# Norms on another engine, a routing call in two, another order at a stage's end, and selections in other places

## The chip, the cores and the metric

The kernel runs on one core of one Trainium2 chip. The metric is the device time of one execution in microseconds (us), measured over several runs; beside it stands one execution taken by the hardware profiler. The engines are TensorE (PE; its weight loads are listed as PEld), VectorE (DVE), ScalarE (ACT), GpSimd (POOL) and SyncE (SP, which here issues DMAs). Each runs its own list of instructions in order, and they wait for one another by semaphores.

## What is computed

Two layers on `x` of 32 batches x 128 tokens x 128 features, with a context of 32 x 120 x 128. Each layer adds a cross-attention and a mixture of experts to the residual. Cut to what matters:

```
x = x + slots_attention(layernorm(x), ctx)      # 3 rounds: scores, softmax over the slots, GRU cell
x = x + experts0(layernorm(x))                  # 8 experts, top 2, capacity 640 over all tokens
x = x + attention16(layernorm(x), ctx, mask)    # 16 heads of 8
x = x + experts1(layernorm(x))                  # 8 experts, top 2, capacity 20 per batch

layernorm(x) = (x - mean(x)) / sqrt(var(x) + 1e-5)

experts0:  p = softmax(h @ W_router.T + b)          # h: all 4096 tokens in order
           the two best experts of each token; a token's place in an expert's list is
           the number of tokens ahead of it that chose this expert; places from 640 on are dropped
           out[token] = sum over its two experts of p * W_out(relu(W_in(h)))
experts1:  the same, with places counted in each batch alone, 20 places, and biases
```

## The kernel before

Everything lies in on-chip memory as 128 tokens (partitions) x features, batch by batch. Batches are taken in groups of `G = 4`, so there are 8 groups. The order of work on every engine is written out by hand: one function per engine (`sync`, `gpsimd`, `scalar`, `tensor`, `vector`) lists what it does, and waits on named semaphores are the only links.

**First stage (to about 330 us).** The slot attention. Four lanes hold four groups at a time; each group makes three rounds, so there are 24 visits, and a visit is spread over several periods: `period(n)` on each engine does a piece of visits n, n-1, n-2, n-3. Groups 0 to 3 take periods 0 to 11, groups 4 to 7 periods 12 to 23. Ahead of its first visit a group needs a layer norm of the input: `x_stats` (mean and variance, VectorE), `x_power` and `x_norm` (small roots, GpSimd), `x_out` (VectorE writes the normalised group `xh`), `x_turn` (TensorE transposes it). After its third visit it needs `f_turn` (TensorE turns the slots back), `f_add` (VectorE adds them to the residual `xs`), `f_stats` (VectorE), `f_power` (GpSimd), `f_out` (VectorE writes the normalised `hs`), `f_turn2`, `f_keepT`, `f_logits`, `f_keep_logits` (transposes and router logits on TensorE, ScalarE, TensorE, VectorE).

**Routing of the first experts.** `routing(c, ...)` on VectorE, in pieces `first`, `second`, `pick`, `take`, `place`, `rows_of`, `fix`, some 45 small instructions per call. A call takes a range of batches; `CALLS` has five of them. Within a call `ranks` on TensorE counts the tokens ahead, and a scan on VectorE (`tensor_tensor_scan`) carries the counts from one call to the next; it runs over all 8 x 32 columns each time. ScalarE makes the exponentials (`router_exp`). A call ends with `slot_i`, the row of each token in each of its two experts' lists. GpSimd then scatters: one indirect DMA per batch and choice, 64 in all, each writing 128 rows of `hs` into a list in HBM. Scatters begin in period 20 and are written between GpSimd's other pieces. When all have landed, SyncE loads the rows of the first two experts and TensorE starts.

After period 23 the order of the first stage's end is written out: the last visits, the norms and logits of groups 4 to 7, calls 2 to 4, and the 20 units of `keys` (transposes, keys and values of the context for the second attention; TensorE with `keys_out` on ScalarE).

**Experts (to 414), second attention (to about 669).** The attention runs over batches in `STEPS` of -5 to 36, where step n works on batches n+5 down to n-5. In step n VectorE makes maxima, norms and residuals, GpSimd the roots for the norms (`power1`) and masks. The second routing has three calls (`CALLS1`, batches to 16, to 24, to 32), whose pieces stand in steps 21 to 34, the last behind the steps.

**Second experts.** Here rows are not scattered but picked by products: for each batch a selection `sel` (128 tokens x 160 places, a one where a token has a place) is multiplied with `hs` (`dispatch`, one per group). A selection comes from GpSimd for the first `POOLED = 2` groups (`select(b)`, one batch, three instructions), from VectorE for the others (`select(g)`, one group, eight instructions). `dispatch(0)` to `dispatch(2)` stand ahead of the `ranks` of the last call on TensorE, the others behind. GpSimd then builds the gate rows (`gated`, `joined`) for the combination after the experts.

## Time and profile before

| | |
|---|---|
| median of 3 runs | 798.9 us (797.67 to 799.01) |
| profiled execution | 799.22 us, span 797.4 us, mean granted clock 0.930 |
| busy share of the span | TensorE 87%, weight loads 64%, VectorE 63%, GpSimd 51%, ScalarE 50% |
| chain that ended last | TensorE 63%, VectorE 18%, ScalarE 9%, GpSimd 3%, DMA 2%, issue 4% |
| TensorE's busy tenths in 40 equal slices | 8 or 9 in most; 7, 6, 6 and 3 in slices 14 to 17 (259 to 339 us) |

Busy time is the time in which an engine runs an instruction. A stretch's end is set by the chain that ends last in it, not by the busiest engine, so the rows below are read for waits: a row of the timeline gives start, duration, engine, line, operation, what is written from what, and in brackets the idle time before it and what ended it. The granted clock is the share of TensorE's full 2.4 GHz: 1.00 is 2.4 GHz, 0.50 is 1.2 GHz, and a value between is a mean over both. In the rows by stretch each engine has its busy time and, in brackets, its count of instructions; the last three numbers are the granted clock, the DMA share and GB/s.

### The profile page before, as it was taken

To read this page: it belongs to the slowest core of one execution; us is meant where nothing else is said; L and a number is where in the kernel's file an instruction comes from. 1 tells how busy PE (TensorE), PEld (TensorE's weight loads), DVE (VectorE), ACT (ScalarE), POOL (GpSimd) and SP (SyncE) were. 2 spreads that over 40 slices of the span, in tenths; PEclk is the share of its full clock that TensorE was granted. 3 is DMA by queue.
4 is the path that set the end of the run, shared out by engine and by line. 5 is a ranking of instruction groups with operands and counts; after the bars stand their busy time and mean duration, and the time that the engine had idled before them with its cause. 6 is when DMAs were issued, how large, how long until landed. Compare 5 with 4: busy or idle time off the path is not lost.

```text
span 797.4 us, 15777 instructions
## 1 busy us (share of the span) xinstructions
PE 696.3 (87%) x5556; PEld 508.2 (64%) x5556; DVE 502.9 (63%) x1529; ACT 402.4 (50%) x1105; POOL 409.1 (51%) x566
## 2 busy tenths in 40 slices
PE   5899998899888766399975999999999994799997
PEld 3666566556555454288861677777767773678887
DVE  4666779888888883022214678888888867723322
ACT  4778766656665413223340566666666651322232
POOL 6512123311186456810006678888877544699920
PEclk9999999999999957799995899999999997689999
DMA  8200500000011000224421011100000000224534
GB/s 192 59 13 25 198 1 1 0 2 1 2 39 41 23 20 10 56 64 119 132 72 41 23 28 32 27 23 17 13 12 13 6 2 1 79 60 119 142 100 109
DMA packets 58474, 38.21 MB, mean 48 GB/s; under 512 B 9194, under 2 KB 53924, under 8 KB 58404
## 3 DMA queue, kind: packets, MB, share of 16 engines
q1 hardware_dynamic: 52996, 31.60, 14.7%
q0 software_dynamic: 4096, 5.28, 2.4%
q8 instruction: 41, 0.67, 0.3%
q10 hardware_dynamic: 1312, 0.43, 0.3%
q14 instruction: 29, 0.24, 0.1%
HBM read 26.25 MB, written 14.16 MB: 51 GB/s over the span
## 4 chain that ended last, share of the span: by engine, by line
PE 63%; DVE 18%; ACT 9%; issue 4%; POOL 3%; DMA 2%; ACTq 0%; POOLq 0%; DVEq 0%
PE ps L1234 9%; PE ps L1243 9%; PE ps L1306 5%; PE ps L1290 4%; PE ps L1310 4%; PE ps L1281 3%; PE ps L1388 3%; ACT hT L730 3%; PE ps L1061 2%; PE ps L1098 2%; PE ps L1046 2%; PE ps L1442 2%; DVE mxa L1861 2%; POOL rows L505 1%; PE ps L1081 1%
## 5 line engine op out<-in xcount | busy, mean ns | idle before, releaser
L594 POOL DMA_INDIRECT yg<-res,slot_i x64 | 68.8, 1075 | 91.7 <-DMA res<-ye 75.3
L1861 DVE TENSOR_REDUCE mxa<-ps 128x8 f32<-128x960 f32 x64 | 74.1, 1157 | 39.2 <-PE ps L1290 38.9
L901 ACT ACTIVATE pT<-ps 120x1024 f32<-120x1024 f32 x64 | 65.5, 1024 | 59.8 <-PE ps L1310 59.8
L1243 PEld LDWEIGHTS ps<-w,hT 128*128 128x128 f32 x640 | 76.5, 192 | 5.1
L505 POOL DMA_INDIRECT rows<-hs,slot_i x64 | 65.7, 1026 | 22.2 <-issue 17.8
L1243 PE MATMUL ps<-w,hT 128*128 128x128 f32 x640 | 76.6, 275 | 0.0
L1306 PE MATMUL ps<-qT,kb 32*120 32x128 f32 x1024 | 73.6, 282 | 0.8 <-ACT nmr L918 0.8
L1290 PE MATMUL ps<-kb,qT 32*128 32x480 f32 x256 | 72.4, 643 | 0.0
L1306 PEld LDWEIGHTS ps<-qT,kb 32*120 32x120 f32 x1024 | 61.0, 180 | 1.7 <-ACT nmr L918 1.3
L614 POOL TENSOR_SCALAR nmh<-mk 128x480 bf16<-128x480 int32 x32 | 59.5, 1861 | 2.8
L1839 DVE TENSOR_SCALAR hT<-ps 128x320 f32<-128x320 f32 x32 | 15.7, 492 | 61.9 <-PE ps L1234 61.9
L730 ACT ACTIVATE hT<-ps,nb,rc 120x128 f32<-120x128 f32 x96 | 42.5, 458 | 7.5 <-DVE nb L1527 7.5
L869 ACT ACTIVATE hT<-ps,cols 128x320 f32<-128x320 f32 x32 | 16.9, 527 | 53.8 <-PE ps L1234 53.8
L443 POOL TENSOR_TENSOR pw<-cs,eps_rms 128x4 f32<-128x4 f32 x16 | 3.5, 222 | 77.2 <-ACT hT L737 77.2
L1281 PE MATMUL ps<-nmh,ident_bf 128*128 128x480 bf16 x128 | 38.1, 381 | 4.5 <-DVE mxa L1861 4.3
L1310 PE MATMUL ps<-nmr,adds 128*120 128x512 bf16 x128 | 41.1, 403 | 0.0
L1234 PE MATMUL ps<-xe1T,w 128*128 (+1 forms) x128 | 39.8, 457 | 1.2 <-ACT xe1T L950 1.2
L1234 PE MATMUL ps<-rowbuf,w 128*128 128x320 f32 x128 | 39.3, 452 | 0.9 <-ACT rowbuf L861 0.9
L894 ACT ACTIVATE kb<-kT,band 128x120 f32<-128x120 f32 x128 | 40.0, 397 | 0.0
L1290 PEld LDWEIGHTS ps<-kb,qT 32*128 32x128 f32 x256 | 20.0, 191 | 27.0 <-issue 27.0
L1836 DVE TENSOR_SCALAR hT<-ps,cols 128x320 f32<-128x320 f32 x32 | 17.6, 550 | 29.9 <-PE ps L1234 29.3
L909 ACT ACTIVATE xT<-ps 128x384 f32<-128x384 f32 (+2 forms) x38 | 16.7, 439 | 39.0 <-PE ps L1393 26.4
(270 smaller groups left out, 1844.8 us busy)
## 6 DMA issues: line engine op xcount, KB each, us to landing
res<-ye SPq DMA_DIRECT2D x16, 320.0 KB, 2.9
w<-in_L_ffn_W_dram SPq DMA_DIRECT2D x16, 256.0 KB, 3.6
c_s<-in_ctx_dram SPq DMA_DIRECT2D x12, 240.0 KB, 3.7
rows<-ye SPq DMA_DIRECT2D x8, 320.0 KB, 3.8
rowbuf<-rows SPq DMA_DIRECT2D x8, 320.0 KB, 3.9
yb<-res SPq DMA_DIRECT2D x8, 320.0 KB
xs<-in_x_dram SPq DMA_DIRECT2D x8, 256.0 KB, 7.0
w<-L_ffn_experts_inter_dram SPq DMA_DIRECT2D x8, 256.0 KB, 3.2
```

The lines of the kernel that those rows point to most:

```text
L505: pool.indirect_dma_start(out=rows_d, out_offset=bass.IndirectOffsetOnAxis(ap=slot_i[:, k, b:b + 1], axis=0), in_=hs[:, b, :], in_offset=N ...
L594: pool.indirect_dma_start(out=yg[v][:, k, :], out_offset=None, in_=res_d[0], in_offset=bass.IndirectOffsetOnAxis(ap=slot_i[:, k, b:b + 1], ...
L614: pool.tensor_scalar(nmh[b % 4][:, :, :, 2:32], mk[v][:, :].rearrange("p (g t) -> p g t", g=HG).unsqueeze(1).to_broadcast([128, HG, HG, 30 ...
L730: last = act.activation(ex[q % 2][:, b, :], lower(q)[0:M, b * S:(b + 1) * S], ACT.Exp, bias=nb[q % 2][:, b:b + 1], scale=rc[g][0:M, b:b + ...
L901: act.activation(pT[b % 2][0:M, 2 * half:2 * half + 2, :], ps[0:M, 2:4, :], ACT.Exp).then_inc(C["p"], 1)
L1234: last = pe.matmul(bank[2 + 2 * (c % 2) + j][:, 0:CAP0 // 2], w1[s][:, c * 128:(c + 1) * 128], x, start=True, stop=True)
L1243: last = pe.matmul(bank[6 + r // 4][:, (r % 4) * D:(r % 4 + 1) * D], hT[s][:, c, r * 128:(r + 1) * 128], w2[s][:, c, :], start=(c == 0 and ...
L1281: pe.matmul(bank[g % 2][:, 0:HG * M].rearrange("p (j g t) -> p j g t", j=HG, g=HG), ident_bf[:, :], nmh[b % 4][:, 0, :, 2:32].unsqueeze(1) ...
L1290: last = pe.matmul(bank[g % 2][:, 0:HG * M], qT[b % TURNS][rows, :], kb[b % TURNS][rows, :, :].rearrange("p j m -> p (j m)"), start=False, ...
L1306: pe.matmul(bank[2 + g % 2][0:M, j * S:(j + 1) * S], kb[b % TURNS][rows, j, :], qT[b % TURNS][rows, :], start=(j == 0), stop=False)
L1310: last = pe.matmul(bank[2 + g % 2][0:M, :], adds[:, g, :], nmr[b % 2][:, :], start=False, stop=True)
L1861: dve.tensor_reduce(mxa[b % 2][:, 8 * half:8 * half + 8].rearrange("p (g j) -> p g j", g=2), ps[:, 0:2, 0:HG * M].rearrange("p g (j m) -> ...
```

## The change

Six things are altered.

1. The normalisation itself moves from VectorE to ScalarE for `f_out` (all 8 groups) and for `x_out` of groups 4 to 7: four activations with scale 1/sd and bias -mean/sd. GpSimd makes the bias (`x_shift`, and two more instructions in `f_power`). ScalarE's `x_norm` and `f_norm` stand at the end of a period, behind its other pieces.
2. The fifth routing call of the first experts (batches 24 to 31) becomes two of four batches.
3. The running count of a call is kept in tiles of n+1 columns per expert, so the scan covers 8 x 9 or 8 x 5 columns; a copy carries the last column on.
4. The first stage's end has another order: groups 6 and 7 get their transposes, logits and calls ahead of the keys, `f_turn2(4)` stands ahead of `gates(22)`, and `ranks` of calls 2 to 4 stand between a group's `f_turn2` and its `f_logits`. On GpSimd the eight scatters of call 1's second choice stand together ahead of `f_power(5)`, and one scatter that stood behind `f_power(7)` stands ahead of it.
5. GpSimd's own waits for itself use one semaphore (`settle`).
6. Selections: GpSimd makes those of three groups instead of two, two per step in steps 31 to 34; VectorE makes the others in halves of two batches, in other places of the steps.

```diff
-        CALLS = ((0, 8), (8, 16), (16, 20), (20, 24), (24, 32))
+        CALLS = ((0, 8), (8, 16), (16, 20), (20, 24), (24, 28), (28, 32))
-        POOLED = 2
+        POOLED = 3
...
+            def settle(ins):
+                own_pool[0] += 1
+                ins.then_inc(pool_own, 1)
+                pool.wait_ge(pool_own, own_pool[0])
...
             def f_power(g):
-                power(mvf[g % 2][:, :, 1], lrf[g % 2], 128, g + 1, "f_mv", "f_pw", lpf[g % 2], "f_rr", eps_ln)
+                v = g % 2
+                pool.wait_ge(A["f_mv"], g + 1)
+                pool.tensor_tensor(lpf[v][:, :], mvf[v][:, :, 1], eps_ln[:, :], ALU.add)
+                settle(pool.tensor_scalar(ngf[v][:, :], mvf[v][:, :, 0], -1.0, None, ALU.mult))
+                if g >= 2:
+                    pool.wait_ge(A["f_ln"], g - 1)
+                settle(pool.tensor_tensor(lrf[v][:, :], lpf[v][:, :], minus_half[:, :], ALU.pow))
+                pool.tensor_tensor(nmf[v][:, :], ngf[v][:, :], lrf[v][:, :], ALU.mult).then_inc(A["f_rr"], 1)
+
+            def x_shift(g):
+                v = g % 2
+                settle(pool.tensor_scalar(ngx[v][:, :], mvx[v][:, :, 0], -1.0, None, ALU.mult))
+                pool.wait_ge(A["x_rr"], g + 1)
+                pool.tensor_tensor(nmx[v][:, :], ngx[v][:, :], lrx[v][:, :], ALU.mult).then_inc(A["x_nm"], 1)
...
             f_power(4)
-            scatter(1, 1, 8, 12)
+            scatter(1, 1, 8, 16)
             f_power(5)
-            scatter(1, 1, 12, 16)
+            scatter(2, 0, 16, 19)
             f_power(6)
-            scatter(2, 0, 16, 19)
+            scatter(2, 0, 19, 20)
             f_power(7)
-            scatter(2, 0, 19, 20)
             scatter(2, 1, 16, 20)
-            for c in (3, 4):
+            for c in (3, 4, 5):
...
-                for b in {30: (0,), 31: (1,), 32: (2,), 33: (3,), 34: (4,), 35: (5,), 36: (6, 7)}.get(n, ()):
+                for b in {30: (0,), 31: (1, 2), 32: (3, 4), 33: (5, 6), 34: (7, 8), 35: (9,), 36: (10, 11)}.get(n, ()):
                     select(b)
...
+            def f_norm(g):
+                act.wait_ge(A["f_rr"], g + 1)
+                for b in range(G):
+                    last = act.activation(hs[:, g * G + b, :], xs[:, g * G + b, :], ACT.Identity, scale=lrf[g % 2][:, b:b + 1],
+                                          bias=nmf[g % 2][:, b:b + 1])
+                last.then_inc(A["f_ln"], 1)
+
+            def x_norm(g):
+                act.wait_ge(A["x_nm"], g - LANES + 1)
...
+                if LANES <= n - 7 < 2 * LANES:
+                    x_norm(n - 7)
+                if live(n - LANES) and turn_of(n - LANES) == ITERS - 1:
+                    f_norm(group_of(n - LANES))
...
             sums(23)
+            f_turn2(4, upper(0))
             gates(22)
-            f_turn2(4, upper(0))
+            f_logits(4, upper(0))
             f_turn(21)
             sums_back(23)
-            f_logits(4, upper(0))
             gates(23)
             f_turn(22)
             f_turn2(5, upper(1))
+            ranks(2, bank[1])
             f_logits(5, upper(1))
-            ranks(2, bank[1])
             f_turn(23)
+            f_turn2(6, upper(2))
+            ranks(3, bank[3])
+            f_logits(6, upper(2))
+            f_turn2(7, upper(3))
+            ranks(4, bank[1])
+            f_logits(7, upper(3))
             keys(0)
             keys(1)
...
+            ranks(5, bank[3])
+            for u in range(2, len(units)):
                 keys(u)
...
                         dve.tensor_tensor(ex(gmb), ex(gm[0]), ex(gv), ALU.add)
-                        step(dve.tensor_tensor(ex(gs), ex(gm[0]), ex(gv), ALU.add))
-                        step(dve.tensor_tensor_scan(flat(gp), flat(chain), flat(gs), 0.0, ALU.mult, ALU.add))
-                        dve.tensor_tensor(ex(gme), ex(gp), ex(gs), ALU.subtract).then_inc(f["pos"], 1)
+                        step(dve.tensor_tensor(gs[:, :, 1:n + 1], ex(gm[0]), ex(gv), ALU.add))
+                        step(dve.tensor_tensor_scan(flat(gq), flat(ch), flat(gs), 0.0, ALU.mult, ALU.add))
+                        dve.tensor_tensor(ex(gme), gq[:, :, 1:n + 1], gs[:, :, 1:n + 1], ALU.subtract).then_inc(f["pos"], 1)
+                        if c + 1 < len(CALLS):
+                            after = counts[CALLS[c + 1][1] - CALLS[c + 1][0]][1]
+                            dve.tensor_copy(after[:, :, 0:1], gq[:, :, n:n + 1])
...
-            def select(g):
-                for j in range(G):
+            def select(g, part):
+                k = 2 * (g - POOLED) + part
+                for j in (2 * part, 2 * part + 1):
...
+            GAPS = {33: (3, 1), 35: (4, 0)}
             def step(n):
                 maxima(n, 0)
+                if n == 36:
+                    select(4, 1)
+                    select(5, 0)
...
                     dve.bn_aggr(mvb[b4 % 2][:, :], stb[b4 % 2][:, :]).then_inc(C["mv2"], 1)
                 maxima(n, 1)
+                if n in GAPS:
+                    select(*GAPS[n])
...
                 elif n == 32:
                     late[1].pick()
+                    select(3, 0)
...
                     late[1].fix()
-                    select(2)
-                    select(3)
-                elif n == 35:
-                    select(4)
...
             r.first(C["lgev"], B)
-            select(5)
             r.second()
             r.pick()
+            select(5, 1)
             r.take()
...
-            select(6)
-            select(7)
+            for g in (6, 7):
+                for part in range(2):
+                    select(g, part)
```

In the order of the first stage's end on VectorE, `f_out(4)` to `f_out(7)` are gone, call 2 starts directly behind `f_keep_logits(4)`, and the calls 4 and 5 follow one another, each behind the logits of its own group; on ScalarE `f_norm(4)` to `f_norm(7)` stand ahead of `f_keepT` of the same group, and all `keys_out` behind the last `router_exp`.

## Rows read from the trace of the kernel before

**Rows 1.** Stretches: us; busy PE, PEld, DVE, ACT, POOL; granted clock; DMA.

```profile
262.00:298.00 36.00, 24.73 (x102) 17.04 (x103) 32.17 (x144) 8.98 (x16) 17.53 (x20) 0.70 0.07 22
669.00:698.00 29.00, 16.85 (x73) 14.72 (x73) 22.50 (x87) 7.01 (x19) 17.03 (x25) 0.62 0.20 55
```

**Rows 2.** The chain that ended last, first stage: start, us, what.

```profile
329.96 2.08 DMA rows<-hs,slot_i
335.13 1.31 PE ps L1214 x5
```

**Rows 3.** GpSimd, 218 to 331: instructions, busy us, mean ns, idle before.

```profile
L505 POOL DMA_INDIRECT rows<-hs,slot_i x64 | 65.7, 1026 | 22.2 <-issue 17.8 <-DVE slot_i L1683 4.3
```

**Rows 4.** Timeline of GpSimd at the first stage's end.

```profile
290.92 0.20 POOL L443 TENSOR_TENSOR lpf<-mvf,eps_ln 128x4 f32<-128x4 f32 x1 [0.41 <-DVE mvf L1477]
310.87 0.96 POOL L505 DMA_INDIRECT rows<-hs,slot_i  x1 [2.12 <-DVE slot_i L1683]
```

**Rows 5.** VectorE from 262 to 298 us, as rows 3.

```profile
L1498 DVE TENSOR_SCALAR hs<-xs,mvf,lrf 128x128 f32<-128x128 f32 x16 | 4.4, 352 | 0.0
```

**Rows 6.** Timeline of VectorE: scan, statistics of group 7, last slots.

```profile
195.32 0.69 DVE L1649 TENSOR_TENSOR_SCAN gp<-chain,gs 128x256 f32<-128x256 f32 x1
196.04 0.22 DVE L1650 TENSOR_TENSOR gme<-gp,gs 128x64 bf16<-128x64 f32 x1
290.45 0.38 DVE L1477 BATCH_NORM_AGGREGATE mvf<-stf 128x2 f32<-128x6 f32 x4
309.91 0.17 DVE L1682 CAST slot_i<-sl 128x8 int32<-128x8 f32 x1
```

**Rows 7.** Timeline of TensorE: the transposes of `hs` in the first stage.

```profile
139.37 0.66 PE L1026 MATMUL ps<-ident,hs 128*128 128x128 f32 x4 [0.81 <-DVE hs L1498]
152.03 0.66 PE L1026 MATMUL ps<-ident,hs 128*128 128x128 f32 x4 [0.80 <-DVE hs L1498]
163.72 0.60 PE L1026 MATMUL ps<-ident,hs 128*128 128x128 f32 x4
173.96 0.65 PE L1026 MATMUL ps<-ident,hs 128*128 128x128 f32 x4 [0.44 <-DVE hs L1498]
```

**Rows 8.** The page's costly groups: ScalarE's exponentials of the first stage.

```profile
L730 ACT ACTIVATE hT<-ps,nb,rc 120x128 f32<-120x128 f32 x96 | 42.5, 458 | 7.5 <-DVE nb L1527 7.5
```

**Rows 9.** Timeline of ScalarE, periods 12 and 13.

```profile
134.27 1.14 ACT L712 ACTIVATE v_s<-ps,rc 120x128 f32<-120x128 f32 x4
135.76 0.62 ACT L772 ACTIVATE snT<-ps 128x512 f32<-128x512 f32 x1
147.59 0.60 ACT L772 ACTIVATE snT<-ps 128x512 f32<-128x512 f32 x1 [0.70 <-PE ps L1052]
```

**Rows 10.** Timeline of VectorE at the end of the attention.

```profile
669.30 1.07 DVE L1868 TENSOR_SCALAR rowbuf<-iota_row,sl 128x160 f32<-128x160 f32 x4
673.89 0.28 DVE L1903 TENSOR_TENSOR xs<-ps,xs 128x128 f32<-128x128 f32 x1
675.74 0.35 DVE L1915 TENSOR_SCALAR hs<-xs,mvb,rsb 128x128 f32<-128x128 f32 x1 [1.02 <-POOL rsb L579]
686.46 0.23 DVE L1656 COPY gp<-ps 128x64 f32<-128x64 f32 x1 [0.86 <-PE ps L1109]
```

**Rows 11.** Timeline of GpSimd: first and last instruction of one selection.

```profile
644.14 0.69 POOL L621 TENSOR_SCALAR rowbuf<-iota_row,sl 128x160 f32<-128x160 f32 x1
645.60 0.52 POOL L626 TENSOR_TENSOR rowbuf<-rowbuf,wqk 128x160 f32<-128x160 f32 x1
```

**Rows 12.** Timeline of VectorE: one line in two steps.

```profile
638.84 0.23 DVE L1923 SCALAR_TENSOR_TENSOR nmh<-mxa,nmh 128x16 bf16<-128x16 f32 x1
645.61 0.60 DVE L1923 SCALAR_TENSOR_TENSOR nmh<-mxa,nmh 128x16 bf16<-128x16 f32 x1
```

**Rows 13.** Timeline of TensorE: the last keys; two dispatches.

```profile
323.96 1.04 PE L1177 MATMUL ps<-wT,cT 128*120 128x128 f32 x8
...
681.74 4.63 PE L1410 MATMUL ps<-rowbuf,hs 128*128 128x160 f32 x16 [1.76 <-POOL rowbuf L626]
```

More of the change, by code:

```diff
@@ L109, in build @@
         gme = sb("gme", [128, E, B], BF16)
-        gs = sb("gs", [128, E, B])
+        counts = {n: (sb(f"chain{n}", [128, E, n + 1]), sb(f"gs{n}", [128, E, n + 1]), sb(f"gq{n}", [128, E, n + 1])) for n in (4, 8)}
         gv = sb("gv", [128, E, B])
@@ L721, in f_keepT @@
                 act.activation(fT[g % 2][:, :], o[:, :], ACT.Identity).then_inc(A["f_T2e"], 1)
+            def f_norm(g):
[6 more added lines that the diff above has]
+                act.wait_ge(A["x_nm"], g - LANES + 1)
+                act.wait_ge(A["x_T"], g - 1)
+                act.wait_ge(A["sn"], g - 1 if g < LANES + 2 else 2 * LANES + g - 1)
+                for b in range(G):
+                    last = act.activation(xh[g % 2][:, b, :], xs[:, g * G + b, :], ACT.Identity, scale=lrx[g % 2][:, b:b + 1],
+                                          bias=nmx[g % 2][:, b:b + 1])
+                last.then_inc(A["x_ln"], 1)
             def exponentials(q):
@@ L1493, in x_out @@
                 last.then_inc(A["x_ln"], 1)
-            def f_out(g):
-                dve.wait_ge(A["f_rr"], g + 1)
-                for b in range(G):
-                    last = dve.tensor_scalar(hs[:, g * G + b, :], xs[:, g * G + b, :], mvf[g % 2][:, b, 0:1], lrf[g % 2][:, b:b + 1],
-                                             ALU.subtract, ALU.mult)
-                last.then_inc(A["f_ln"], 1)
             def f_add(q):
@@ L1725, in period @@
                     x_stats(n - 6)
-                if LANES <= n - 7 < 2 * LANES:
-                    x_out(n - 7)
-                if done is not None:
-                    f_out(group_of(done))
                 r = routes[0]
@@ L1780, in _ @@
             values(23)
-            f_out(4)
             new_slots(21)
@@ L1787, in _ @@
             f_keep_logits(4, upper(0))
+            r = routes[2]
+            r.first(A["f_lgev"], 5)
             new_slots(22)
             f_stats(5)
-            r = routes[2]
-            r.first(A["f_lgev"], 5)
+            r.second()
+            r.pick()
             reset(23)
             new_input(23)
-            f_out(5)
-            r.second()
-            r.pick()
-            new_slots(23)
             f_add(22)
-            f_stats(6)
             r.take()
@@ L1806, in _ @@
             r.first(A["f_lgev"], 6)
-            f_out(6)
             f_add(23)
             f_stats(7)
-            r.second()
-            r.pick()
-            f_out(7)
-            r.take()
-            r.place()
-            r.rows_of()
-            r.fix()
-            f_keep_logits(6, upper(2))
-            f_keep_logits(7, upper(3))
-            r = routes[4]
-            r.first(A["f_lgev"], 8)
             r.second()
@@ L1826, in _ @@
             r.fix()
+            f_keep_logits(6, upper(2))
+            for c in (4, 5):
+                r = routes[c]
+                r.first(A["f_lgev"], c + 3)
+                r.second()
+                r.pick()
+                r.take()
+                r.place()
+                r.rows_of()
+                r.fix()
+                if c == 4:
+                    f_keep_logits(7, upper(3))
             def experts_dve(l):
```

90 lines of the change are left out of this document (47 added, 43 removed).

## The prediction

> **What bounds the kernel now.** I read the busy table by stretches first: no engine fills the stretches that the change touches. Between 262 and 298 us VectorE is busy 32.17 of 36.00 us and TensorE runs at a granted clock of 0.70; between 669 and 698 VectorE has 22.50 of 29.00 us and TensorE 16.85 [rows 1]. So these stretches are set by orders and waits, and the whole kernel is a relay: first stage to about 330, experts to 414, attention to 669, selection to 698, experts and combination to 797.4. A stretch that ends earlier moves all that follows.
>
> Second, the chain that ended last. The first stage ends with GpSimd's scatters: the last is issued at 329.96, and TensorE's first work for the experts starts at 335.13, after the rows have landed and been loaded [rows 2]. There are 64 scatters, 1.026 us each, with 17.8 us of issue gaps among them, 1.30 us apiece (1.27 where nothing else runs) [rows 3]. From GpSimd's power for group 7 at 290.92 on they stand back to back but for one wait of 2.12 us at 310.87 for the slots of the last routing call [rows 4].
>
> Third, TensorE's waits in the first stage: at 139.37, 152.03 and 173.96 its transposes of `hs` wait 0.81, 0.80 and 0.44 us for VectorE's normalisation [rows 7]. Fourth, the end of the attention: VectorE builds selections at 669.30 in the middle of the last steps, so that the residual of batch 31 waits until 673.89, and the ranks of the last call come back at 686.46 [rows 10].
>
> **The profiled run and the median.** The profiled execution took 799.22 us with a span of 797.4; the runs' median is 798.9. I sum against the execution and give the result against the median, 0.3 us lower.
>
> **First stage, norms to ScalarE.** Twelve normalisations of four batches leave VectorE (eight `f_out`, four `x_out`): the 16 `hs` instructions of 262 to 298 took 4.4 us, 1.1 us for each four [rows 5]. They become four ScalarE activations each, with scale and bias from a tile. No row has exactly that. Nearest: four with a scale alone took 1.14 us [rows 9]; with scale, bias and a sum one takes 0.458 us [rows 8], four unpipelined 1.83 us. I take 1.4, for the sum's share falls away, and keep both ends. Below 1.14 there is no reason to go: the tile has 128 columns, as those have, and one operand more.
>
> They stand behind the last evacuation of a period. In period 12 that one starts at 135.76 and lasts 0.62 [rows 9]; two normalisations, 2.8 us, end at 139.1 where TensorE started at 139.37: 0.2 us won. From TensorE's transpose (139.37) to the end of the next such evacuation (147.59 and 0.5 until the next may start) it is 8.7 us [rows 7, 9], so with a price x for four, the four periods end at 136.3 + 3 x 8.7 + 7x = 162.4 + 7x, against 173.96 in the trace. With x = 1.4 this is 1.8 us won; in period 15, at 163.72, TensorE didn't wait for VectorE [rows 7], which takes back 0.5, so 1.3. With 1.14 at most 1.9; with 1.83 a loss of 0.4. GpSimd gets two and four small instructions more per group, 0.28 us each; in periods 10 to 15 it idles for microseconds between its groups, and the added shift is done about 8 us before ScalarE wants it: nothing.
>
> **Shorter scan.** Each call scanned 256 columns in 0.69 us; now 72 or 40. The next instruction, with 64 columns, takes 0.22 [rows 6]; a scan of 72 I put at 0.3, and the copy that carries the count on costs 0.1 on the engine. The calls of periods 17 and 20 stand on VectorE's path: 2 x 0.3 = 0.6 us (0 to 0.8). First stage: 1.9 us.
>
> **End of the first stage.** Up to the statistics of group 7, which ended at 290.8 [rows 6], VectorE has the same work in another order, less three normalisations (3 x 1.1) and one long scan (0.3). It was nearly full [rows 1], so work taken away counts almost wholly; I leave 0.6 for new waits (TensorE does the transposes of group 4 ahead of `gates(22)`, which then start about 1 us later). The statistics end 3.0 earlier, at 287.8. GpSimd's power for group 7 began at 290.92 [rows 4]; now it ends at about 290.5, with 0.6 us of queue behind the power of group 6 and a scatter, and 1.9 us for four instead of two instructions; before it ended at 292.2: 1.7 won. Behind it stand 28 scatters instead of 29 (1.3), and the wait at 310.87 goes, for the last eight batches come in two calls (2.12 less an issue gap of 0.30: 1.8). Sum 4.8 us. Its cover: the slots of call 5 must be there before GpSimd has done 20 scatters, at about 316. The last call gave its slots at 309.91 [rows 6]; starting 3.0 earlier and with one more call of 7 us behind it, it would be 314 at worst, and as the first half's logits come earlier I expect 307. ScalarE's price moves this term by 0.3 per group at most. Ends: 3.0 (the wait for the fifth call stays) and 6.5 (power 7 doesn't queue).
>
> The scatter order moves four scatters of call 1 ahead of the power of group 5, into a time in which GpSimd waited. The transposes of the keys move behind the routing: they ended at 325.0 [rows 13], 10.1 us ahead of the rows. One pair more now stands behind the last ranks, 2.0 to 3.5 us, while the rows come 5 us earlier: still 1.5 us or more of slack. With the gap before the experts so short, the clock could stay at 2.4 GHz; I don't count on it.
>
> **End of the attention.** Selections of groups 2 and 3 leave step 34: from 669.30 to 673.89, 4.6 us [rows 10]. What is late next is TensorE's logits of that step, at about 671.2, and a piece of 1.2 us, put into the 1.02 us in which VectorE waited for GpSimd's power, pushes them by 0.2: batch 31 starts at 671.4, 2.5 us earlier. But GpSimd now makes two selections in each of steps 31 to 34; one takes 2.0 us (644.14 to 646.1) [rows 11], so in step 34 it is done at 673.0 and the power that VectorE waits for comes at 673.8: `hs` of batch 31 starts at 673.9 instead of 675.74 [rows 10], 1.8 us won. Then half a selection less stands ahead of the last logits (+0.5), half a selection less inside the last call (+1.2): its positions are ready 3.6 us earlier. The ranks stand on TensorE behind `dispatch(2)`, which now needs GpSimd's selections of batches 8 to 11: step 35 and 36 have three of them, done at 679.9. The 16 matmuls of two dispatches took 4.63 us at 681.74 [rows 13], so the ranks come at 682 to 683.2, and VectorE takes them at 682.4 to 683.5 instead of 686.46: 3.0 to 4.1 won. Behind that, selections in two halves cost four more waits, 0.2. I take 3.3 us (2 to 4). GpSimd's gate rows start as much earlier and end 10 us ahead of their use, so nothing new waits there.
>
> Here two engines meet. VectorE's L1923 took 0.60 us beside GpSimd's addition of a selection, and 0.23 without [rows 11, 12]. Four selections more in steps 31 to 34 make 4 x 0.37 = 1.5 us at most, mostly in VectorE's waits: inside the range of this term. The Trainium skill, "GPSIMD Engine Reference", section Key points, says that GpSimd shares its SBUF interfaces with VectorE and collides with VectorE instructions of two SBUF inputs; it would speak against putting more selections on GpSimd in these steps. By that rule the term would be the one of the second rival below.
>
> **Sum.** 1.9 + 4.8 + 3.3 = 10.0 us: 799.2 - 10.0 = 789.2 for the execution, 788.9 against the median.
>
> **Rivals.** First, ScalarE takes VectorE's place in the first stage and the calls wait there: price x at 1.83, first stage +0.4 - 0.3, end of the stage 3.6, attention 3.3: about 792.1. For it speaks that ScalarE is the last engine of periods 12 to 15; against it, that the row with the bound price also sums. Chance 0.15.
>
> Second, GpSimd and VectorE hold each other up at the end of the attention: the pair of selections no longer fits (4.9 us of 5.2 in the shortest step), each step is late by 0.4 or more, and the term of 3.3 is gone: 792.2. Chance 0.12.
>
> Third, the keys end after the rows: if TensorE keeps 1.2 GHz through them, a pair takes 3.5 instead of 2.0 us, and with seven pairs still to come the end moves out by about 10 us, 5 past the rows: 794. Against it: at 312 to 325 they ran at the short times. Chance 0.08.
>
> Fourth, slower than before: an activation with both operands from a tile is so dear that 162.4 + 7x passes the other gains. The gains behind the first stage are 8.1 and the scan's 0.6, so x must reach (173.96 + 8.7 - 162.4) / 7 = 2.9 us, 0.72 per activation against 0.458 in the dearest row. At 0.75 it is 800.7. Chance 0.04.
>
> That the change doesn't do what it says has little room: it is an order written out by hand.
>
> **How the numbers follow.** Forecast 788.9, chance 0.61, its own range 785.5 to 791.5; the four rivals hold 0.39. A measurement of this kernel tells about 0.2%, 1.6 us. For 8 in 10 the range takes the forecast's ends (first stage -0.1 to 2.7, end 3.0 to 6.5, attention 2 to 4) without their joint extremes, and the first two rivals: 785.0 to 793.5. Faster 0.94, same 0.02, slower 0.04.
>
> **What would show it.** Right: TensorE's transposes of `hs` in periods 12 to 15 wait for ScalarE and not for VectorE, four activations in about 1.4 us; no scatter waits for slots after the power of group 7, the last one starts near 323; VectorE takes the last ranks some 13 us earlier than 686.46 and experts start near 688. Wrong: a scatter of call 4 or 5 that waits for slots, a TensorE that turns keys when the rows have landed, or steps 31 to 34 that are longer than before.

## The result

| | before | after |
|---|---|---|
| median, runs of one chip | 798.35 us (797.67 to 799.01) | 786.68 us (785.52 to 789.79) |
| profiled execution's span, granted clock | 797.4 us, 0.930 | 784.4 us, 0.946 |

The ratio is 0.9855 (95% interval 0.983 to 0.9879): 11.7 us faster, where 788.9 (785.0 to 793.5) was forecast. Sign, size and range held. The terms of the sum did not: two came out smaller, one almost twice as large, and a gain that stands in no step came on top.

Since the kernel is a relay, I cut both executions at the same seven places and compare the stretches. These are the places in the trace of after: slots of the first visit (VectorE), last scatter (GpSimd), rows of the first expert, first scores of the attention, the last batch's residual (VectorE), first matmuls of the second experts, and the last combination. Each line has start, duration, engine, what it is, and in brackets the wait before it; the fourth line, the matmuls behind the rows, ends no stretch and is read for TensorE's clock.

```profile
44.60 0.69 DVE L1633 SCALAR_TENSOR_TENSOR sT<-uu,nn 128x512 f32<-128x512 f32 x1
325.15 0.97 POOL L514 DMA_INDIRECT rows<-hs,slot_i  x1 [0.30 <-issue]
330.40 1.30 PE L1259 MATMUL ps<-ident,rowbuf 128*128 128x128 f32 x5 [7.25 <-DMA rowbuf<-rows]
332.63 5.90 PE L1279 MATMUL ps<-rowbuf,w 128*128 128x320 f32 x12 [0.94 <-ACT rowbuf L907]
424.63 1.01 PE L1326 MATMUL ps<-nmh,ident_bf 128*128 128x480 bf16 x2
666.96 0.29 DVE L1949 TENSOR_TENSOR xs<-ps,xs 128x128 f32<-128x128 f32 x1 [1.98 <-PE ps L1404]
687.84 3.49 PE L1279 MATMUL ps<-xe1T,w 128*128 x12 [1.18 <-ACT xe1T L996]
778.73 1.95 PE L1487 MATMUL ps<-yb,hT 80*128 80x128 f32 x16
```

Of before, [rows 2, 10] show the last scatter, the rows and the residual; its other places, and the first matmuls of its first experts:

```profile
45.11 0.69 DVE L1591 SCALAR_TENSOR_TENSOR sT<-uu,nn 128x512 f32<-128x512 f32 x1
337.37 5.55 PE L1234 MATMUL ps<-rowbuf,w 128*128 128x320 f32 x12 [0.94 <-ACT rowbuf L861]
428.56 1.01 PE L1281 MATMUL ps<-nmh,ident_bf 128*128 128x480 bf16 x2
698.02 6.12 PE L1234 MATMUL ps<-xe1T,w 128*128 x12 [1.18 <-ACT xe1T L950]
791.68 1.95 PE L1442 MATMUL ps<-yb,hT 80*128 80x128 f32 x16
```

The differences of these starts, for the two kernels and for each experiment below (the twenty-first visit's slots, at 251.98 us before and 250.35 after, cut the first stage in two):

| stretch, us | before | after | e1 | e2 | e3 | e4 | e5 | e6 | e7 | e8 | e9 | e10 | e11 | e12 |
|---|---|---|---|---|---|---|---|---|---|---|---|---|---|---|
| first slots to 21st visit | 206.87 | 205.75 | 206.92 | 207.39 | 206.93 | 206.66 | 205.65 | 205.63 | 205.69 | 205.66 | 205.76 | 205.70 | 205.74 | 207.27 |
| to last scatter | 77.98 | 74.80 | 78.07 | 74.88 | 77.97 | 74.85 | 74.76 | 74.87 | 73.38 | 74.78 | 74.87 | 72.26 | 74.86 | 74.83 |
| to rows | 5.17 | 5.25 | 5.33 | 5.17 | 5.40 | 5.18 | 5.18 | 5.10 | 5.11 | 5.24 | 5.25 | 5.24 | 5.16 | 5.47 |
| to attention | 93.43 | 94.23 | 93.47 | 93.33 | 92.96 | 93.32 | 94.31 | 94.11 | 93.23 | 91.06 | 94.07 | 90.82 | 91.37 | 92.70 |
| to last residual | 245.33 | 242.33 | 242.36 | 242.13 | 245.40 | 242.21 | 242.26 | 243.43 | 242.16 | 242.89 | 243.37 | 242.17 | 242.06 | 242.42 |
| to second experts | 24.13 | 20.88 | 20.74 | 22.60 | 22.87 | 20.73 | 21.03 | 21.67 | 21.39 | 21.78 | 20.55 | 20.55 | 20.72 | 21.29 |
| to last combination | 93.66 | 90.89 | 91.17 | 92.37 | 91.02 | 90.88 | 91.07 | 92.39 | 92.75 | 93.75 | 90.88 | 90.88 | 90.88 | 90.88 |

Before against after, the columns give 1.1 + 3.2 - 0.1 - 0.8 + 3.0 + 3.25 + 2.8 = 12.4 us; the other 0.5 of the 13 us of span is the start-up ahead of the first slots (43.4 to 45.4 us in these fourteen executions, whatever the kernel). Where a stretch is the same code in several columns it agrees within some 0.4 us, and in the first two rows within 0.15. The outliers that I looked into (the first row of e2 and e12, the second of e10, the attention of e6, and the two rows at the second experts) are stretches with another clock, as shown below.

The row that carries the first stage's end is GpSimd's. Its timeline in after: the power of group 5, the first scatter of the third call, the power of group 7 from first to last instruction, and the scatter behind it.

```profile
273.03 0.19 POOL L525 TENSOR_TENSOR lpf<-mvf,eps_ln 128x4 f32<-128x4 f32 x1 [4.41 <-DVE mvf L1522]
281.16 1.08 POOL L514 DMA_INDIRECT rows<-hs,slot_i  x1 [6.34 <-DVE slot_i L1729]
288.25 0.21 POOL L525 TENSOR_TENSOR lpf<-mvf,eps_ln 128x4 f32<-128x4 f32 x1
289.86 0.22 POOL L530 TENSOR_TENSOR nmf<-ngf,lrf 128x4 f32<-128x4 f32 x1
290.60 1.07 POOL L514 DMA_INDIRECT rows<-hs,slot_i  x1 [0.52 <-issue]
```

The power of group 7 (288.25) has no bracket: its statistics had been there and it stood behind a scatter. The last long wait is at 281.16, for the slots of the third call; from there to the last scatter at 325.15 GpSimd has nothing but issue gaps. The wait of [rows 4] at 310.87 is gone.

### The profile page after: what moved, and what is told of

Read it like the earlier page. It is cut to its first block, busy times and chain, and to the rows that moved or that the text cites. A ratio compares the mean times of both kernels' runs of the same rounds, so it can differ in the third digit from the quotient of the medians.

```text
span 784.4 us, 15888 instructions
## 1 busy us (share of the span) xinstructions
PE 688.6 (88%) x5558; PEld 503.4 (64%) x5558; DVE 491.6 (63%) x1518; ACT 421.7 (54%) x1154; POOL 420.8 (54%) x604
## 4 chain that ended last, share of the span: by engine, by line
PE 62%; DVE 13%; ACT 10%; issue 6%; POOL 6%; DMA 2%; ACTq 0%; POOLq 0%; DVEq 0%
PE ps L1279 9%; PE ps L1288 9%; PE ps L1351 5%; PE ps L1335 5%; PE ps L1355 4%; PE ps L1326 4%; PE ps L1433 3%; POOL rows L514 3%; ACT hT L771 3%; PE ps L1092 2%; PE ps L1107 2%; PE ps L1487 2%; PE ps L1144 2%; DVE mxa L1901 2%; ACT hs L751 1%
## 5 line engine op out<-in xcount | busy, mean ns | idle before, releaser
L1279 PE MATMUL ps<-xe1T,w 128*128 (+1 forms) x128 | 37.2, 433 | 1.2 <-ACT xe1T L996 1.2
L1433 PE MATMUL ps<-pT,vx 128*32 128x128 f32 x1024 | 34.6, 276 | 0.0
```

Of the source, the lines that this page charges most:

```text
L1279: last = pe.matmul(bank[2 + 2 * (c % 2) + j][:, 0:CAP0 // 2], w1[s][:, c * 128:(c + 1) * 128], x, start=True, stop=True)
```

## The experiments

All ran beside the kernel before on one chip, three sets of four; the kernel before had 798.28, 798.07 and 799.47 us in them. Medians are compared within a set, and across sets by their ratio to the kernel before: after itself ran in the second set (e5), and with the result.

**e1: the selections alone.** The kernel before with item 6 of the change and nothing else.

```diff
-        POOLED = 2
+        POOLED = 3
...
-            select(5)
             r.second()
             r.pick()
+            select(5, 1)
             r.take()
```

> The kernel before with the selections of the change alone (GpSimd three groups, VectorE's halves in their new places). The forecast's term for this part was 3.3 us: 795.0 against 798.35 of the kernel before. What I now think from the two traces: not half but a whole selection of 2.5 us left the front of the last routing call and the other half lies in the wait for the ranks, so the end of the attention gives 6.3 us, and TensorE starts the second experts at 2.4 GHz instead of 1.2 GHz, which gives 2.6 more: 789.5. If the end of the attention gives 6.3 and the clock falls all the same: 792.0.

Measured: 790.46 us, ratio 0.9911 (0.9884 to 0.9938), 7.8 us. By the table 3.0 us come ahead of the last residual, 3.4 between it and the second experts, 2.5 behind, much as in after (3.0, 3.25 and 2.8). The forecast's 3.3 is too small for this part; the reading from the traces stands.

**e2: half a selection put back ahead of `second`.**

```diff
+            select(5, 1)
             r.second()
             r.pick()
-            select(5, 1)
             r.take()
```

> The changed kernel with one half selection, select(5, 1), moved from behind pick to ahead of second of the last routing call, which is where the forecast's sum had it. If its place behind pick was covered by the wait for the ranks, as I now think, the ranks come back about 1.2 us later and the time is 787.9 against 786.7. If the ranks wait for TensorE's dispatches in any case: 0.2 us or less, 786.8.

Measured: 790.56 us, 0.99 (0.9879 to 0.9921), some 4 us slower than after, more than either expected. The rows split it. The ranks now wait for VectorE, where in after they came right behind the dispatches, without a wait. TensorE's timelines of e2 and of after:

```profile
679.58 0.20 PE L1155 MATMUL ps<-gmb,before 128*128 128x64 bf16 x1 [1.46 <-DVE gmb L1698]
...
687.18 2.50 PE L1455 MATMUL ps<-sel,hs 128*128 128x160 f32 x8 [0.93 <-DVE sel L1914]
690.86 4.98 PE L1279 MATMUL ps<-xe1T,w 128*128 x12 [1.18 <-ACT xe1T L996]
```

```profile
676.63 0.20 PE L1155 MATMUL ps<-gmb,before 128*128 128x64 bf16 x1
...
682.69 3.97 PE L1455 MATMUL ps<-sel,hs 128*128 128x160 f32 x16 [2.36 <-DVE sel L1914]
```

In after the ranks came 9.67 us behind the residual; here it is 11.32, so 1.65 later on TensorE (VectorE takes them 0.9 later, see the next section). The last dispatch and part of the experts' first matmuls are at 1.2 GHz (2.50 and 4.98 us against 1.35 and 3.49 at 2.4; in after the two dispatches, 3.97 us, were partly at 1.2 too). That is most of the rest, with 1.6 us in the first stage, which this edit doesn't touch (see the last section).

**e3: the kernel before with TensorE kept at work ahead of the second experts.** Transposes of the identity, into a bank that nobody reads; I call them fillers.

```diff
             for g in range(3, B // G):
+                spin({6: 11, 7: 9}.get(g, 0), bank[4])
                 dispatch(g)
+            spin(7, bank[4])
             pe.wait_ge(L["dev"], B // G)
```

> The kernel before with transposes of the identity added on TensorE, into a bank that nobody reads: 11 ahead of the dispatch of group 6, 9 ahead of that of group 7, 7 behind it, 0.145 us each at 2.4 GHz, all in time in which TensorE idled. If the clock at the start of the second experts is the 2.6 us that the two traces differ by (12 matmuls 6.12 us against 3.49, and the last dispatch 2.50 against 1.2): 3.5 to 4 us faster, 794.6. If the start is paced by ScalarE's copies or by weights: no change or up to 0.5 slower, 798.4 to 798.9.

Measured: 794.95 us, 0.9962 (0.9948 to 0.9976), 3.3 us faster. TensorE's timeline, the last dispatch, the last fillers and the first matmuls of the experts:

```profile
692.84 1.35 PE L1414 MATMUL ps<-sel,hs 128*128 128x160 f32 x8 [0.48 <-DVE sel L1879]
694.02 0.93 PE L1402 MATMUL ps<-ident 128*128 128x128 f32 x7
695.36 3.49 PE L1234 MATMUL ps<-xe1T,w 128*128 x12 [0.41 <-ACT xe1T L950]
```

The same twelve matmuls take 3.49 instead of 6.12 us, at a granted clock of 1.00 instead of 0.56: the clock alone, with nothing else of the change. So the 2.8 us behind 687.84 in after, where the granted clock is 1.00 as well, are a change of clock and not of work. Ahead of the second experts the fillers give another 1.3 us (24.13 to 22.87).

**e4: the normalisations of periods 10 to 15 back on VectorE**, the rest, GpSimd's new instructions too, as after.

> The changed kernel with the normalisations of periods 10 to 15 (f_out of groups 0 to 3, x_out of groups 4 to 7) back on VectorE, as before; GpSimd still makes the biases. The forecast gave the move 1.3 us of the first stage: 788.0 against 786.7. With ScalarE's four activations at 1.54 to 1.65 us, start to start, instead of 1.4, the forecast's own formula gives 162.4 + 7 x 1.6 = 173.6, 0.3 less than the trace of before, and less the half us of period 15 nothing: then 786.7, and the scan has the rest of the 1.65 us that the first stage gained. In the first rival of the forecast (ScalarE as dear as VectorE) it is 786.3.

Measured: 786.53 us, 0.9856 (0.9838 to 0.9873), not to be told from after. The table can: 206.66 to the 21st visit against 205.75, so the move is worth 0.9 us there. TensorE's timelines of after and of e4 show where it is won:

```profile
139.29 0.66 PE L1072 MATMUL ps<-ident,hs 128*128 128x128 f32 x4 [1.17 <-ACT hs L751]
151.01 0.66 PE L1072 MATMUL ps<-ident,hs 128*128 128x128 f32 x4
...
172.92 0.66 PE L1072 MATMUL ps<-ident,hs 128*128 128x128 f32 x4 [0.40 <-ACT hs L751]
```

```profile
139.08 0.66 PE L1068 MATMUL ps<-ident,hs 128*128 128x128 f32 x4 [0.81 <-DVE hs L1543]
151.74 0.66 PE L1068 MATMUL ps<-ident,hs 128*128 128x128 f32 x4 [0.80 <-DVE hs L1543]
```

From the first to the second of these transposes it is 11.72 us instead of 12.66, for the second ones no longer wait; the other distances agree within 0.1.

The first stage gained 1.1 us, and the other 0.2 is not the scans alone. At the first of these transposes after and e4 are 0.4 us behind the kernel before (94.69 and 94.65 us from the first slots against 94.26). VectorE's timeline of after shows the loss; the same instruction had no wait in the kernel before:

```profile
120.79 0.69 DVE L1615 TENSOR_TENSOR tokn<-ps,rs 128x512 f32<-128x512 f32 x1 [0.97 <-POOL rs L455]
```

GpSimd's two new instructions of `x_shift`, 0.26 and 0.20 us, stand ahead of the root `rs` that VectorE wants here; the root also took 1.54 us instead of 1.01, and the trace doesn't say why. e2 and e12 have the same wait of 0.97; e1 and e3, with the old code, have none. From the fourth transposes to the 21st visit, where both shortened scans stand, e4 takes 77.42 us against 78.02 before: 0.6. So the 1.1 us are 0.9 for the norms, 0.6 for the scans and 0.4 lost to GpSimd. Such stretches repeat to 0.15 us (e2 and e12 apart, see the last section), where a median of five moves by two.

**e5: the changed kernel again**, in the second set.

> The changed kernel itself, beside the next three on one chip: 786.7 as before. In its profile I look for what of the difference to the kernel before is in every execution (the stretch from the first visit's slots to the last scatter, 280.55 us against 284.85) and what comes and goes with TensorE's clock (the first twelve matmuls of the first experts took 5.90 us, those of the second 3.49).

Measured: 785.43 us (784.64 to 788.9), 0.9851 (0.9827 to 0.9875); 280.41 us from first slots to last scatter. Its five executions lie at 784.6 to 785.4 and at 787.6 and 788.9, two groups.

**e6: the last two routing calls as one.**

```diff
-        CALLS = (... (24, 28), (28, 32))
+        CALLS = (... (24, 32))
...
-            ranks(4, bank[1])
             f_logits(7, upper(3))
             keys(0)
             keys(1)
-            ranks(5, bank[3])
+            ranks(4, bank[1])
```

> The changed kernel with the last two routing calls joined into one of eight batches, and the order else as changed. The forecast gave 1.8 us to the two calls (no wait for the last slots): 788.5 by that. In the trace of after the last slots are there at 307.86, 8 us ahead of GpSimd's twentieth scatter behind power 7; a joined call would wait for group 7's logits at about 294 and give its slots near 302, while GpSimd comes to them at 290.6 + 12 x 1.275 = 305.9. So I now think that the other order alone removed the wait: 786.7, no change.

Measured: 789.21 us, 0.9878 (0.9857 to 0.9898): by the time alone the forecast's 1.8 us would seem confirmed. By the rows it is not. VectorE gives the last slots at 303.75, and GpSimd comes to them at 305.91 without a wait (timelines of VectorE, GpSimd and TensorE):

```profile
303.75 0.17 DVE L1727 CAST slot_i<-sl 128x8 int32<-128x8 f32 x1
...
305.91 0.97 POOL L514 DMA_INDIRECT rows<-hs,slot_i  x1 [0.30 <-issue]
...
689.37 5.01 PE L1277 MATMUL ps<-xe1T,w 128*128 x12 [1.17 <-ACT xe1T L995]
```

From first slots to last scatter it is 280.50 us, as in after. The loss lies hundreds of microseconds on, against e5: 1.2 in the attention, where the granted clock between 10 and 20 us behind the first scores was 0.55 against 0.73, and 0.6 and 1.3 ahead of and behind the start of the second experts, whose first matmuls had 0.69 against 1.00.

**e7: the third call's slots earlier.**

```diff
             r.pick()
-            reset(23)
-            new_input(23)
-            f_add(22)
             r.take()
...
             r.fix()
-            new_slots(23)
+            reset(23)
+            new_input(23)
+            f_add(22)
             f_stats(6)
+            new_slots(23)
...
+            ranks(2, bank[1])
             f_turn2(5, upper(1))
-            ranks(2, bank[1])
...
+            scatter(2, 1, 16, 18)
             f_power(7)
-            scatter(2, 1, 16, 20)
+            scatter(2, 1, 18, 20)
```

> The changed kernel with the slots of the third call (batches 16 to 19) earlier: VectorE does the call through to its end ahead of reset(23), new_input(23) and f_add(22), its ranks stand ahead of f_turn2(5) on TensorE, and two of its scatters stand ahead of the power of group 7. In the trace of after GpSimd idles 6.34 us until 281.16 and then has no gap up to the last scatter at 325.15: 32 scatters and two powers. If that row sets the end, its start comes 1.9 us earlier and the end with it: 784.9. If the power of group 7, which hangs on the statistics of group 7, sets the end, as the forecast's sum had it, nothing changes (two scatters are only moved past it): 786.7.

Measured: 786.46 us, 0.985 (0.9834 to 0.9866), no change in time.

```profile
279.55 1.08 POOL L514 DMA_INDIRECT rows<-hs,slot_i  x1 [4.39 <-DVE slot_i L1730]
```

In GpSimd's timeline the wait ahead of the third call's scatters is 4.39 instead of 6.34 us, and the last scatter comes 1.4 us earlier in the table, although two more scatters now stand ahead of the power of group 7. So GpSimd's gapless row, which starts with the third call's slots, sets the end, and not that power. Counted from the first slots the row starts 2.0 us earlier; 0.5 of them went to the power of group 6, which took 2.3 instead of 1.8 us. The gain was lost at the second experts, whose first matmuls were partly at 1.2 GHz (5.36 us).

**e8: TensorE kept at work ahead of the first experts.** After with 44 transposes of the identity behind the keys.

> The changed kernel with 44 transposes of the identity added on TensorE behind the keys (6.4 us at 2.4 GHz), in the 7.25 us in which it waited for the rows of the first experts. If the start of the first experts runs at 1.2 GHz only because TensorE idled ahead of it: the five transposes take 0.71 instead of 1.30 and the first twelve matmuls 3.5 instead of 5.9: 2.4 to 3.0 us faster, 784.0. If the start is paced by the rows or the weights: no change, or up to 0.5 slower where the transposes end after the rows.

Measured: 788.85 us, 0.9882 (0.9865 to 0.9899), where 784.0 was expected. The profiled execution, at 786.19 us, is the quickest of its four; the others (788.63 to 789.24) have no profile. In it, what I expected of the first experts came: 91.06 us to the attention instead of 94.2. It was lost again 350 us later, as TensorE's timeline shows at both places:

```profile
329.12 0.74 PE L1264 MATMUL ps<-ident,rowbuf 128*128 128x128 f32 x5 [0.92 <-DMA rowbuf<-rows]
330.80 3.49 PE L1284 MATMUL ps<-rowbuf,w 128*128 128x320 f32 x12 [0.94 <-ACT rowbuf L907]
...
681.08 2.50 PE L1460 MATMUL ps<-sel,hs 128*128 128x160 f32 x8 [0.93 <-DVE sel L1919]
684.85 6.37 PE L1284 MATMUL ps<-xe1T,w 128*128 x12 [1.27 <-ACT xe1T L996]
```

**e9 to e12: both places filled**, so that the clock at the second experts is the same in all four: after (e9), and with the edits of e7 (e10), e6 (e11) and e2 (e12). 32 to 66 transposes behind the keys, and

```diff
             for g in range(3, B // G):
+                spin({6: 18, 7: 8}.get(g, 0), bank[4])
                 dispatch(g)
+            spin(8, bank[4])
```

> The changed kernel with transposes of the identity in TensorE's waits ahead of both experts: 40 behind the keys, 18 ahead of the dispatch of group 6, 8 ahead of that of group 7, 8 behind it. With fillers ahead of the first experts alone these started at 2.4 GHz and won 2.5 us by the rows, but the second experts then started at 1.2 GHz and lost as much; the unfilled kernel falls now on the one side and now on the other (785 or 788 to 789). If that is so, filling both gives 2.5 us more than the quicker executions of the changed kernel, 782.5, and a spread of 2 us or less. If the fillers only push the low clock to another place: 785 to 787.

> As the run before it, and with the slots of the third call earlier (32 transposes behind the keys, for the wait there is shorter). By the rows of that variant without fillers the last scatter came 1.4 us earlier, counted from the first visit's slots, while its time did not move, for the second experts started at 1.2 GHz. If the row of scatters sets the end of the first stage, it is now 1.4 us faster than the run before it: 781.1. If the power of group 7 sets it: the same, 782.5.

> The kernel with both fillers, and the last two routing calls joined into one (66 transposes behind the keys, for these end earlier there). Without fillers the joined call cost 2.5 to 3.8 us in time while its last scatter stood where that of the changed kernel stands. If that loss was the low clock alone: the same as with two calls, 782.5. If two calls are worth the forecast's 1.8 us: 784.3.

> The kernel with both fillers, and the half selection select(5, 1) moved ahead of second in the last routing call. By the rows of that variant without fillers the last selection came 0.9 us later, counted from the residual of batch 31, and the rest of its 3.9 us was low clock. So 0.9 to 1.2 slower than with both fillers alone: 783.5. If the half's place costs nothing: 782.5.

Measured: e9 784.28 us (781.89 to 787.29), 0.981 (0.9791 to 0.9829); e10 782.5 (780.09 to 786.12), 0.9799 (0.9772 to 0.9825); e11 785.36, 0.9833 (0.9817 to 0.9849); e12 786.13, 0.9834 (0.9819 to 0.9848). The second experts and what follows now take 90.88 us in all four. The spread did not fall to 2 us as expected (5.4 in e9). I put that down to the fillers behind the keys: they are a fixed number, and the keys ended at another time in e9 (278.2 us behind the first slots) than in e8 (279.8). With one profile of each kernel it isn't shown. In e9's profiled execution, its slowest, TensorE idled 3.13 us between the fillers and the rows, in e10's 0.37. TensorE's timelines of e9 and of e10:

```profile
330.68 0.95 PE L1264 MATMUL ps<-ident,rowbuf 128*128 128x128 f32 x5 [3.13 <-DMA rowbuf<-rows]
332.57 6.11 PE L1284 MATMUL ps<-rowbuf,w 128*128 128x320 f32 x12 [0.94 <-ACT rowbuf L907]
```

```profile
328.28 0.74 PE L1265 MATMUL ps<-ident,rowbuf 128*128 128x128 f32 x5 [0.37 <-DMA rowbuf<-rows]
329.95 3.49 PE L1285 MATMUL ps<-rowbuf,w 128*128 128x320 f32 x12 [0.94 <-ACT rowbuf L908]
```

Of the pairs: two calls against one (e9, e11) differ by 0.01 us in the stretch to the last scatter, so two calls give nothing there; their medians, with executions that overlap from 783.0 to 787.0, leave it open. The early third call (e10) wins 2.6 us in that stretch, more than the 1.4 of e7, whose code is the same up to there. The other 1.2 is clock. TensorE's timelines of e7 and of e10, behind the slots of the 21st visit:

```profile
252.80 1.87 PE L1108 MATMUL ps<-snT,g_s 128*120 128x128 f32 x8
```

```profile
252.91 1.04 PE L1108 MATMUL ps<-snT,g_s 128*120 128x128 f32 x8
```

In the 4 us from there the granted clock is 0.57 in e7 and 1.00 in e10, and the statistics of group 5 and the third call's slots then come 1.1 us earlier in e10. The other thirteen profiles all have the low clock here, so in the one execution of e10 that is profiled this is luck. In the median e10 wins 1.8 us, within the intervals. The half ahead of `second` (e12) costs 0.7 us between residual and second experts. **e10 has the lowest median here**: 2.0% under before, where after is 1.5%; against e9 alone its gain is not outside the intervals.

## Why the forecast was right, and where its steps were not

**Norms and scan: 1.9 forecast, 1.1 found.** The mechanism held in part: in after the transposes of `hs` wait for ScalarE, at 139.29 and 172.92 for 1.17 and 0.40 us, and not at all between. The price was off, as ScalarE's timeline of after shows: four activations start 1.54 us apart and last 1.67, where I took 1.4.

```profile
136.04 1.67 ACT L760 ACTIVATE xh<-xs,nmx,lrx 128x128 f32<-128x128 f32 x4
137.58 1.65 ACT L751 ACTIVATE hs<-xs,nmf,lrf 128x128 f32<-128x128 f32 x4
```

By my own formula, 162.4 + 7x, that takes 1 us from the 1.3, yet e4 found 0.9 won. The formula lets TensorE wait for ScalarE in all four periods; it waited in the first and the last alone, and the gain is VectorE's wait at the second transposes, which is gone whatever x is. The two bounds that I gave don't follow from the formula either: less the half us of period 15, x = 1.14 gives 3.1 us and not "at most 1.9", and x = 1.83 a loss of 1.75 and not 0.4. The scan took 0.31 instead of 0.69 us, and its 0.6 came. The step that failed is the "nothing" for GpSimd's added instructions: I asked when ScalarE wants the shift, and not what else stands behind it on GpSimd. That cost 0.4 us (e4).

**End of the first stage: 4.8 forecast, 3.2 found.** Two of the three terms held: one scatter fewer behind the power and the wait at 310.87 gone, 2.7 us of the 3.1 put down for them. The step that failed is "the statistics end 3.0 earlier", with the power of group 7 in their wake. VectorE's timeline of after has the last instruction of these statistics:

```profile
286.98 0.38 DVE L1522 BATCH_NORM_AGGREGATE mvf<-stf 128x2 f32<-128x6 f32 x4
```

They ended at 287.4 instead of 290.8, and of these 3.5 us 1.6 had been won before (0.5 of start-up, 1.1 of the first stage): 1.9 of their own instead of 3.0. Where VectorE's order lost the rest I haven't traced. The power of group 7 ended at 290.1 instead of 292.2, 0.5 of its own instead of 1.7. Earlier statistics would not have moved it: it started 0.9 us behind them, straight behind a scatter, in a queue without a gap that starts with the third call's slots, and it is the start of that queue which moves the end (e7). I had read the power's bracket in [rows 4] as the chain, and did not ask what GpSimd would do once that bracket was gone. And the cause named for the lost wait, "the last eight batches come in two calls", is wrong: one call in the new order doesn't wait either (e6, e11). The order alone did it.

**End of the attention: 3.3 forecast, 6.25 found.** The residual came 3.0 us earlier (2.5 forecast), so far the step holds. Then I wrote that half a selection less stands inside the last call. In the changed code `select(5, 1)` stands behind `pick`: a whole selection left the path to the ranks, and the half that stayed lies in part in the time in which VectorE would wait for them. In VectorE's timeline of after:

```profile
667.71 0.84 DVE L1909 TENSOR_SCALAR raw<-iota_row,sl 128x160 f32<-128x160 f32 x2
...
670.33 0.95 DVE L1914 SCALAR_TENSOR_TENSOR raw<-iota_row,sl,raw 128x160 f32<-128x160 f32 x2
...
676.35 0.22 DVE L1698 TENSOR_TENSOR gmb<-gm 128x64 bf16<-128x64 f32 x1
676.49 0.51 DVE L1909 TENSOR_SCALAR raw<-iota_row,sl 128x160 f32<-128x160 f32 x2
677.04 0.68 DVE L1914 SCALAR_TENSOR_TENSOR raw<-iota_row,sl,raw 128x160 f32<-128x160 f32 x2
677.64 0.22 DVE L1702 COPY gp<-ps 128x64 f32<-128x64 f32 x1
```

VectorE takes the ranks (677.64) 10.68 us behind the residual, where before it was 12.57. In e2 and e12 the half stood where I had it: the ranks came 1.65 and 1.44 us later, and VectorE took them 0.9 and 0.7 later. That is a misreading of the diff, and the easiest of these errors to avoid: write down for each moved instruction the two lines between which it stands afterwards. Not all of the 6.25 is work: with fillers ahead of the second experts in both, the stretch from residual to experts is 22.87 (e3) and 20.55 (e9), 2.3 us apart instead of 3.25. So some 0.9 us of it is TensorE's clock, as far as these two runs can be set against each other.

**Not forecast: 2.8 us of clock at the second experts, and 0.8 lost at the first.** I counted a warmer clock at the first experts as a chance; it came out colder there (5.90 us against 5.55 for twelve matmuls), and at the second experts, where I had not asked, it was worth most.

**The rivals.** ScalarE as dear as VectorE (792.1): no, though its price was nearer to that than I had put it. GpSimd and VectorE hold each other up (792.2): they do meet. Two of VectorE's L1914, which read two inputs from SBUF, the on-chip memory, take 0.95 us at 670.33, beside one of GpSimd's selections, and 0.68 at 677.04, with GpSimd idle; two comparisons of L1909 take 0.84 and 0.51. The rule of the Trainium skill that I had set against the change ("GPSIMD Engine Reference", section Key points) agrees with what L1914 shows. But the steps became shorter, not longer (245.33 to 242.33): what the collision cost was less than what the moved selections gave. Keys behind the rows (794): no, TensorE waited 7.25 us for the rows. Dear activations (800.7, though its terms add up to some 800): no. And one of my signs, ranks "some 13 us earlier than 686.46", was not the sum's, which gives 10; it was 8.8.

So that 10.0 us came close to the 13.0 of the two profiles (11.7 by the medians) is in part luck, for errors cancel: 2.4 us too much in the first stage and its end, 3.0 too little in the attention (0.9 of it clock), 2.0 of clock that I had not counted, and half a microsecond of start-up.

## What to carry to other kernels

Where a wait for one producer disappears, look for the start of the gapless row that remains on that engine: what opens that row is the next bound. Here an opening 2.0 us earlier moved the end by 1.4 (e7). Ask of every instruction added to an engine that idles what stands behind it there, and who waits for that. Cut every execution at the same places and compare stretches; a median of a kernel with a clock that comes and goes can credit an edit with a gain or loss that lies hundreds of microseconds away from it. Filling short waits of TensorE ahead of a dense stretch paid in the kernel before (3.3 us, e3). In the changed kernel it did not in one place alone (e8), and with both places filled (e9) the gain is open: 0.981 (0.9791 to 0.9829) against 0.9851 (0.9827 to 0.9875) in e5.

## What the runs showed of the hardware that I had not expected

The same waits end at either clock. Ahead of the last two dispatches TensorE waits 2.36 to 2.38 us in after, e1, e4, e6, e7 and e8, and 1.17 to 1.27 ahead of the second experts. In e1 and e4 both dispatches (1.35 us each) and the experts' first twelve matmuls (3.49 us) ran at 2.4 GHz. In after the two dispatches ran partly at 1.2 GHz (3.97 us) and the experts at 2.4 (3.49 us). In e6, e7 and e8 the first dispatch ran at 2.4, the next at 1.2 for most of it (2.20 to 2.50), and the twelve matmuls took 5.01 to 6.37. The code of this stretch is the same in all six; what I see to differ is the moment at which it starts and the course of the clock ahead of it, which was at 1.2 GHz at the residual and rose 6 to 10 us behind it. Which of them decides isn't shown. From the residual to the end e6, e7 and e8 take 2.3 to 3.8 us more than after. I take that for the cause of the two groups of e5's executions, which isn't shown either, for only one of them has a profile.

Ahead of the first experts a short idle time before the rows goes with the high clock behind them: 0.37 to 1.46 us of idle (e8, e10, e11) gave 3.49 us for twelve matmuls. In the other eleven profiles 1.51 (e12) to 10.56 us (e3) gave 5.1 to 6.1, in no order: 6.11 behind 3.13 us, 5.90 behind 7.25, 5.22 behind 10.56. And 1.46 and 1.51 lie so close that the idle time alone can hardly be what decides.

And the clock can fall in a stage with short waits only: in e2 eight matmuls of the first stage took 2.06 us at 202.36, against 1.13 in after, with the same waits of 0.98 and 0.64 us ahead of them in both; the granted clock of the 5 us from 202 was 0.66 in e2 and 1.00 in the same stretch of after. The stage lost 1.6 us, and e12 lost as much there. What decides on it stays open.
